# An attention kernel: the two halves of a head stacked on the contraction in the score product, and a new order on all engines

### What is the reference?

```
proj = cond @ W_ada.T + b_ada; scale, shift = split(proj)
h = layernorm(x) * (1 + scale) + shift          # x: 64 rows, 128 tokens, 1024
q = h @ Wq.T                                    # 16 heads of 64
c_kv = h @ Wkd.T                                # latent of 256
k, v = c_kv @ Wku.T, c_kv @ Wvu.T               # 4 heads of 64
q, k = rope(q), rope(k)
attn = softmax(q @ k.T / 8)                     # 4 query heads share one k head
out = x + (attn @ v) @ Wo.T
```

### What does the change do?

For one query head the high and the low part of q now stand one above the other on the 128 partitions of the contraction (`qt[:, p, j, side, :]`), for `side` 0 with the high part in the first 64, for `side` 1 with it in the last 64. `kt` has in its first 128 columns the high part of k on both halves, and in the other 128 the low part of k on the half that meets q's high part, zeros on the other. One 256-column product per head then gives two score parts, and 16 products replace 24. A group of four heads fills a pair of neighbouring banks, which all four groups of a row share: ScalarE copies the second parts to SBUF (`copy_scores`), VectorE adds the first parts from PSUM (`add_scores`), and the next group may start when the addition is done. Maxima and exponentials read SBUF. The split of q takes two instructions in place of one on ScalarE and on GpSimd, the high copy of k four in place of two. The upper half of the modulation goes from VectorE to ScalarE (`modulate_rest`). All engines and the DMA queue have another order; in the slots of ScalarE, VectorE and GpSimd below only the new order is printed.

```diff
-        qt = sb("qt", [P, PARTS, 2, 4, P], F32R)
+        qt = sb("qt", [P, 2, 4, 2, P], F32R)
...
-        kt = sb("kt", [P, PARTS, 2, 2 * P], F32R)
+        kt = sb("kt", [P, 2, 2, PARTS, P], F32R)
...
         psq = sb("psq", [P, NSQ, 2 * PER_KV, SQ])
-        A, Bk, Cb, D, E, F, G, H = (bank(f"bank_{n}") for n in "abcdefgh")
+        A, Bk, Cb, G, H = (bank(f"bank_{n}") for n in "abcgh")
+        pair = ctx.enter_context(nc.psum_tensor("bank_pair", [P, 2 * 512], F32))
         Q_BANK = (A, Bk)
-        S_BANK = (E, F, A, D)
-        def s_bank(b, e):
-            return Y_BANK[e - 2] if not again(b) and e >= 2 else S_BANK[e]
+        def heads_of(b_probs, e):
+            return b_probs[:, :, 2 * (e % 2):2 * (e % 2) + 2, :].rearrange("p h j s -> p j h s")
+
+        def pair_part(part):
+            return pair[:, :].rearrange("p (j h m s) -> p j h m s", j=2, h=2, m=PARTS)[:, :, :, part, :]
...
-            def scores(b, p):
-                if live(b):
+            def scores(b, e):
+                if live(b):
+                    p = e // 2
                     pe.wait_ge(qt_ready[p], b + 1)
                     pe.wait_ge(kt_ready, b + 1)
-                    if p == 1:
-                        pe.wait_ge(q_times_table[0], b + 1)
-                    for j in range(PER_KV):
-                        e = 2 * p + j // 2
-                        if again(b) and j % 2 == 0:
-                            pe.wait_ge(exp_done[e], b)
-                        for s, m in PASSES:
-                            mm = pe.matmul(s_bank(b, e)[:, (j % 2) * 2 * P:(j % 2 + 1) * 2 * P],
-                                           qt[:, s, p, j, :], kt[:, m, p, :],
-                                           start=((s, m) == PASSES[0]), stop=((s, m) == PASSES[-1]))
-                        if j % 2:
-                            mm.then_inc(s_done[e], 1)
+                    if e > 0:
+                        pe.wait_ge(s_added[e - 1], b + 1)
+                    elif again(b):
+                        pe.wait_ge(s_added[3], b)
+                    for r in range(4):
+                        j, side = 2 * (e % 2) + r // 2, r % 2
+                        mm = pe.matmul(pair[:, r * 2 * P:(r + 1) * 2 * P], qt[:, p, j, side, :],
+                                       kt[:, p, side, :, :].rearrange("p m s -> p (m s)"), start=True, stop=True)
+                    mm.then_inc(s_done[e], 1)
...
             def slot(i, parity):
-                if last(i - 1):
-                    q_product(i - 1, 0)
                 out_product(i - 3, 0, 0)
-                if not last(i - 1):
-                    q_product(i - 1, 0)
+                ckv_product(i)
+                scores(i - 2, 3)
+                q_product(i, 0)
                 out_product(i - 3, 0, 1)
                 out_product(i - 3, 1, 0)
                 pv_product(i - 2, 0, parity)
-                ckv_product(i)
-                out_product(i - 3, 1, 1)
                 scores(i - 1, 0)
-                q_product(i, 1)
                 kv_product(i)
                 scores(i - 1, 1)
+                out_product(i - 3, 1, 1)
+                q_product(i, 1)
+                scores(i - 1, 2)
                 pv_product(i - 2, 1, parity)
...
+            def copy_scores(b, e):
+                if live(b):
+                    p = e // 2
+                    act.wait_ge(s_done[e], b + 1)
+                    if again(b):
+                        act.wait_ge(pv_done[p], 2 * b)
+                    act.activation(heads_of(probs[p], e), pair_part(1), ACT.Copy).then_inc(s_copied[e], 1)
+
+            def modulate_rest(b):
+                if live(b):
+                    act.wait_ge(xt_loaded, 64 * (b + 1))
+                    act.wait_ge(mod_loaded, 16 * b - 16)
+                    for k in range(4, 8):
+                        h = act.activation(xt[:, :, k, :], xt[:, :, k, :], ACT.Identity, scale=mod[:, k:k + 1],
+                                           bias=mod[:, KC + k:KC + k + 1])
+                    h.then_inc(h_upper, 1)
+
...
-                        hi = act.activation(kt[rows, 0, :, side * P:(side + 1) * P]
-                                            .rearrange("d c (r a) -> d c r a", a=SQ),
-                                            ktr[rows, :, :].rearrange("d (a r) c -> d c r a", a=SQ), ACT.Copy)
+                        raw = ktr[rows, :, :].rearrange("d (a r) c -> d c r a", a=SQ)
+                        for half in range(2):
+                            place = kt[half * HEAD:(half + 1) * HEAD, :, side, 0, :]
+                            hi = act.activation(place.rearrange("d c (r a) -> d c r a", a=SQ), raw, ACT.Copy)
...
-                    act.activation(qt[:, 0, n, :, :], q_raw[:, :, :].rearrange("p t j -> p j t"), ACT.Copy
-                                   ).then_inc(qt_hi[n], 1)
+                    for side in range(2):
+                        rows = slice(side * HEAD, (side + 1) * HEAD)
+                        hi = act.activation(qt[rows, n, :, side, :], q_raw[rows, :, :].rearrange("p t j -> p j t"),
+                                            ACT.Copy)
+                    hi.then_inc(qt_hi[n], 1)
...
                     p = e // 2
                     act.wait_ge(max_ready[e], b + 1)
-                    if again(b):
-                        act.wait_ge(pv_done[p], 2 * b)
                     for r in range(4):
                         n = 4 * e + r
-                        ex = act.activation(probs[p][:, r % 2, 2 * (e % 2) + r // 2, :],
-                                            s_bank(b, e)[:, r * P:(r + 1) * P], ACT.Exp,
-                                            bias=neg_max[:, n:n + 1], accum_out=sums[:, n:n + 1])
+                        place = probs[p][:, r % 2, 2 * (e % 2) + r // 2, :]
+                        ex = act.activation(place, place, ACT.Exp, bias=neg_max[:, n:n + 1], accum_out=sums[:, n:n + 1])
                     ex.then_inc(exp_done[e], 1)
...
             def slot(i, parity):
                 exps(i - 3, 2)
+                copy_scores(i - 3, 3)
+                split_qt_hi(i - 2, 0)
                 exps(i - 3, 3)
                 split_kt_hi(i - 2)
+                split_ckvt_hi(i - 1)
+                modulate_lower(i)
+                split_qt_hi(i - 2, 1)
+                copy_scores(i - 2, 0)
+                exps(i - 2, 0)
+                copy_scores(i - 2, 1)
                 split_y_hi(i - 3, 0)
+                modulate_rest(i)
+                exps(i - 2, 1)
+                copy_v(i - 1, 1 - parity)
+                copy_scores(i - 2, 2)
+                split_y_hi(i - 3, 1)
...
+            def add_scores(b, e):
+                if live(b):
+                    dve.wait_ge(s_copied[e], b + 1)
+                    place = heads_of(probs[e // 2], e)
+                    dve.tensor_tensor(place, pair_part(0), place, ALU.add).then_inc(s_added[e], 1)
+
             def maxima(b, e):
                 if live(b):
-                    dve.wait_ge(s_done[e], b + 1)
-                    dve.tensor_reduce(neg_max[:, 4 * e:4 * e + 4], s_bank(b, e)[:, :].rearrange("p (r s) -> p r s", s=P),
-                                      AX.X, ALU.max, negate=True).then_inc(max_ready[e], 1)
+                    dve.wait_ge(s_added[e], b + 1)
+                    dve.tensor_reduce(neg_max[:, 4 * e:4 * e + 4].rearrange("p (j h) -> p j h", h=2),
+                                      heads_of(probs[e // 2], e), AX.X, ALU.max, negate=True).then_inc(max_ready[e], 1)
...
             def slot(i):
+                maxima(i - 2, 2)
+                row_stats(i + 2)
+                halves_counted(i + 2)
+                square_p(i - 2, 0)
+                split_y_lo(i - 3, 1)
+                add_scores(i - 2, 3)
+                aggregate(i + 2)
+                maxima(i - 2, 3)
+                square_ckv(i)
+                normalise(i + 2)
+                square_q(i - 1, 1)
+                invert(i - 2, 1)
+                add_residual(i - 3, 0)
+                square_x(i + 2)
+                split_kt_lo(i - 1)
+                square_p(i - 2, 1)
+                add_scores(i - 1, 0)
+                turn_k(i)
+                maxima(i - 1, 0)
+                add_scores(i - 1, 1)
+                square_k(i)
+                turn_q(i, 0)
                 maxima(i - 1, 1)
                 add_residual(i - 3, 1)
+                split_y_lo(i - 2, 0)
                 split_h_hi(i + 1)
                 square_q(i, 0)
+                invert(i - 1, 0)
                 turn_q(i, 1)
+                add_scores(i - 1, 2)
...
-                    pool.tensor_tensor(qt[:, 1, n, :, :], q_raw[:, :, :].rearrange("p t j -> p j t"),
-                                       qt[:, 0, n, :, :].bitcast(F32), ALU.subtract
-                                       ).then_inc(qt_ready[n], 1)
+                    for side, signal in ((0, qt_upper_lo[n]), (1, qt_ready[n])):
```

(271 more changed lines are left out.)

### What does the profiler show before the change?

How to read it: one execution, slowest core, us unless ns; L and a number is a source line. 1 busy time by engine, 2 the same in 40 slices (tenths; PEclk the granted TensorE clock), 3 DMA queues, 4 the chain that set the end, 5 groups by cost and what they waited for, 6 DMA issues and landing times.

```text
span 2088.3 us, 33855 instructions
## 1 busy us (share of the span) xinstructions
PE 2043.5 (98%) x10184; PEld 1630.6 (78%) x10184; DVE 1363.1 (65%) x2458; ACT 842.2 (40%) x2837; POOL 962.9 (46%) x777
## 2 busy tenths in 40 slices
PE   6799999999999999999999999999999999999998
PEld 3678878878878878878888888888888888888775
DVE  5866666666666666656656656656666666666653
ACT  2534334344344344344344343343343343343342
POOL 0544444444444444445445445445445445435432
PEclk8999999999999999999999999999999999999999
DMA  9445445445445445445445445445445455454443
GB/s 380 115 126 141 113 121 141 113 122 140 114 123 139 114 124 138 115 124 138 114 126 138 112 127 138 111 128 137 112 129 133 115 129 130 118 130 127 111 111 91
DMA packets 308324, 271.80 MB, mean 130 GB/s; under 512 B 107857, under 2 KB 271825, under 8 KB 307281
## 3 DMA queue, kind: packets, MB, share of 16 engines
q1 hardware_dynamic: 308304, 271.58, 48.9%
HBM read 86.37 MB, written 34.08 MB: 58 GB/s over the span
## 4 chain that ended last, share of the span: by engine, by line
PE 94%; DVE 2%; DMA 1%; POOL 1%; SPq 0%; issue 0%; ACT 0%; DVEq 0%; ACTq 0%; POOLq 0%
PE bank_g L389 17%; PE bank_h L389 17%; PE bank_a L389 16%; PE bank_b L389 16%; PE bank_c L389 13%; PE bank_h L477 3%; PE bank_g L477 3%; PE bank_a L461 2%; PE bank_d L461 2%; PE bank_e L461 2%; PE bank_f L461 2%; DMA ada_w<-in_w_ada 1%; SPq L240 0%; DMA xs<-in_x 0%; DVE wo L878 0%
## 5 line engine op out<-in xcount | busy, mean ns | idle before, releaser
L1076 POOL TENSOR_TENSOR q_nat<-q_nat,turned 128x512 f32<-128x512 f32 x128 | 207.1, 1618 | 632.0 <-DVE turned L768 631.9
L389 PE MATMUL bank_g<-wo,yt 128*128 128x512 f32 x1536 | 379.4, 396 | 0.0
L389 PE MATMUL bank_h<-wo,yt 128*128 128x512 f32 x1536 | 372.4, 391 | 0.0
L389 PEld LDWEIGHTS bank_g<-wo,yt 128*128 128x128 f32 x1536 | 283.4, 188 | 110.6 <-issue 51.9
L389 PE MATMUL bank_b<-wq,ht 128*128 128x512 f32 x1536 | 363.5, 392 | 3.4 <-DVE turned L768 3.4
L389 PE MATMUL bank_a<-wq,ht 128*128 128x512 f32 x1536 | 359.9, 389 | 3.4 <-ACT pb L613 3.4
L389 PEld LDWEIGHTS bank_a<-wq,ht 128*128 128x128 f32 x1536 | 288.1, 188 | 64.8 <-issue 4.7
L389 PEld LDWEIGHTS bank_b<-wq,ht 128*128 128x128 f32 x1536 | 285.4, 189 | 60.9 <-issue 3.7
L389 PEld LDWEIGHTS bank_h<-wo,yt 128*128 128x128 f32 x1536 | 284.3, 188 | 59.4 <-issue 1.6
L602 ACT ACTIVATE qt<-q_raw 128x512 fp32r<-128x512 f32 x128 | 144.8, 1131 | 442.3 <-DMA q_raw<-qsq 442.3
L389 PEld LDWEIGHTS bank_c<-wkd,ht 128*128 128x128 f32 x1536 | 191.3, 194 | 60.7 <-issue 49.5
(11 more groups left out here) (101 smaller groups left out, 2910.8 us busy)
## 6 DMA issues: line engine op xcount, KB each, us to landing
xs<-in_x SPq DMA_DIRECT2D x64, 512.0 KB, 3.9
xt<-xsq SPq DMA_DIRECT2D x256, 128.0 KB, 2.8
q_raw<-qsq SPq DMA_DIRECT2D x512, 64.0 KB, 2.1
pa<-psq SPq DMA_DIRECT2D x256, 128.0 KB, 2.6
pb<-psq SPq DMA_DIRECT2D x256, 128.0 KB, 2.7
res<-in_x SPq DMA_DIRECT2D x64, 512.0 KB, 3.5
out_y<-res SPq DMA_DIRECT2D x128, 256.0 KB, 2.8
ada_w<-in_w_ada SPq DMA_DIRECT2D x8, 1024.0 KB, 11.8
```

The costliest lines, as they stand in the source:

```text
L389: mm = pe.matmul(bank_ap, stationary(s, k), moving(m, k), start=(k == n_k[0] and (s, m) == PASSES[0]), stop=(k == n_k[1] and (s, m) == PAS ...
L1076: pool.tensor_tensor(q_nat[:, :], q_nat[:, :], turned[:, :], ALU.add).then_inc(q_added[n], 1)
```

### What were the times without the change?

| | |
|---|---|
| median of 3 runs | 2089.92 us (2089.45 to 2091.87) |
| profiled execution | 2090.1 us, span 2088.3 us |
| TensorE busy | 2043.5 us (98%), granted clock 0.993 |
| VectorE busy | 1363.1 us (65%) |
| ScalarE busy | 842.2 us (40%) |
| GpSimd busy | 962.9 us (46%) |
| chain that ended last, by engine | PE 94%, DVE 2%, DMA 1%, POOL 1% |

### What happened to the run time?

The kernel needs nearly the same time, 0.4% less.

The changed kernel took 2082.7 us (median of 5 runs, 2080.87 to 2083.66), the one before 2090.3 us (5 runs, 2089.45 to 2091.87). The ratio is 0.996, with a 95% interval of 0.9949 to 0.9971: faster by 0.4%, 7.6 us, where 33 us were forecast. The profiled execution took 2080.87 us, its span is 2079.1 us.

The account below looks back on a forecast made before the run. TensorE was taken as the limit, busy for 98% of the span. Per row 0.96 - 0.25 - 0.2 gave about 0.5 us saved, 33 us in all, hence 2056 us, range 2032 to 2086.

Parts of the forecast that it names:

- Eight score matmuls fewer: TensorE, each batch row: eight fewer score matmuls at 0.12 us each save 0.96 us, 61 us over 64 rows.
- The wait for the shared banks: TensorE between score groups 0 and 1: copy, addition and handovers take 1.6 to 1.7 us, about 0.25 us wait a row.
- The split of k: VectorE's low part of k, 2 x 1.08 us, queued just ahead of group 0: costs 0.2 us a row.
- The start: Start of the kernel, limited by VectorE and fuller after the change: taken at plus or minus a few us.
- The way to a slower kernel: In-order VectorE and ScalarE queues reach additions or k split over 1 us late every row: about 2110 us; slower, chance 0.11.

### Why the prediction had the direction and missed the size

- **Eight score matmuls fewer were priced at 0.96 us a row. Held.** With the eight put back as repeats a row took 0.89 us more (31.85 in place of 30.96); with the wait for the shared banks taken out of the changed kernel a row took 30.51 us against 31.46 before the change, 0.95 less. TensorE was busy without a gap in a row before (310.0 of 310 us), so matmuls that go shorten the row. The Trainium skill, "TensorE: Matmul & The Clock Gate", section "Back-to-back issue gap", gives columns / 2.4 + 2.5 ns as the gap of single matmuls by themselves, without their weight loads; for 256 columns that is 109 ns, an estimate by that page. The 0.11 to 0.12 us here lie at it or slightly above.

- **The wait for the shared banks was put at 0.25 us a row. It was 0.46, so this term was too small.** All groups of scores now go through one pair of banks, and the next group starts when ScalarE has copied and VectorE has added. With group 1 behind the next output product, so that 4.1 us of products and not 1.4 lay between the groups, the kernel took 2056.49 us, 26 us less than the changed one, and each row 0.46 us less. The copy (0.59 us) and the addition (0.69) were sized rightly, the whole chain, put at 1.6 to 1.7 us, somewhat low: from the start of the kv product to the next group went 1.83 us in one row and 1.70 in the next, against 1.39 for the product alone, 0.3 to 0.44 of wait. A group that had waited also took 0.54 us to the product behind it, one that had not 0.47. The idle time that the profile shows there, 0.28 us, is smaller than what the wait costs.

- **The split of k was put at 0.2 us a row on the path. It cost nothing.** Group 0 of the scores started at the pace of the product in front of it. The term rested on 2 x 1.08 us for VectorE's two instructions, but that is a mean: before, the first took 0.61 us and the second, begun while GpSimd was at work, 1.53; after, GpSimd idled there and both took about 0.62. The two errors cancelled: -0.96 + 0.25 + 0.2 = -0.51 was forecast, the profile gives -0.49, 28.6 us over 58 rows. That agreement is partly luck.

- **The start was taken at "plus or minus a few us". This step failed, and it is the main cause of the small gain.** No row or sum stood behind it, although the change gave every engine a new order. Start and end together cost about 19 us more: TensorE idled 29 us from 60 to 200 us, before the change 12. Row 5 entered at 198.7 us in place of 185.8, and 6.5 us of work had moved behind it. One wait alone, for the last split of the output weights, took 8.1 us. With the start's lists on ScalarE, VectorE and the DMA queue put in another order and every instruction kept, the kernel took 2072.61 us, 10.1 less than the changed one (7.7 between the profiled executions), and row 5 entered at 190.2. So two fifths to a half of the loss is order: splits of q and weights that could have run stood behind a copy, an addition or a load of x that waited.

- **The added work of the first rows is the smaller part.** With this work left out for two rows the kernel took 2078.36 us in the given order, 4.3 less than the changed kernel, and 2070.13 us in the reordered start, 2.5 less than with the order alone, with overlapping intervals. Both kernels first zero tiles on GpSimd and enter row 1 almost 3 us later, so the work may be worth up to 5 or 6 us. Moving the weight splits alone gave 2078.52: the first output product came 7.4 us earlier, and most of that was lost again 26 us later, where VectorE and the DMA queue had both stood for the next x and ScalarE's copy of the scores stood behind a split of q. In this start several chains are nearly of the same length, and a single repair returned less than its wait.

- **TensorE's clock adds to it.** The granted clock from 60 to 200 us was 0.88 after and 0.98 before. After 6.6 us of idle time the six kv matmuls of row 1 took 2.76 us, where six take 1.55 in the steady rows, and the granted clock from 73 to 77 us was 0.50: TensorE was at 1.2 and not at 2.4 GHz. The Trainium skill, "TensorE: Matmul & The Clock Gate", section "What's actually happening", has these two levels and the lower one after idling, and the trace agrees. Added up over the products that took longer than their like in the steady rows, the lower clock cost about 10 us of this start and about 3 of the one before, an estimate from these rows. 17 us of idle time and 7 of clock make 24; some 4 us come off, as each row that the start holds has eight score matmuls fewer, and about 20 are left, near the 19 that were read. So the lower clock is about a third of the loss, and it followed the idle stretches.

- **The way to a slower kernel**, additions or the split of k over 1 us late in every row, did not come: the rows show no such wait.

What stays open: of the about 19 us some 3 to 9 are neither in the order that was tried nor in the added work of rows 0 and 1. Other orders of the start, and the added work of rows 2 and 3, were not tried, and which of the moves in the reordered start brought how much was not taken apart.

### What carries over to other kernels?

A gain per row and a loss in the start are two sums. Where a change rewrites the order of all engines, write the start out step by step as carefully as a row: at 64 rows a start that is 19 us longer costs 0.3 us a row. And when a group of banks is shared, count from the starts of the products around the wait, not from the idle time that the profile shows, and put more work than that chain between the two groups. Look at single instructions, too, before a mean goes into a sum: 2 x 1.08 us was 0.61 and 1.53.

### What was not expected of the hardware?

- VectorE's low part of k, 64x256 elements in both kernels, took 1083 ns in the mean before and 629 after. Of the 128 instructions before, 62 took 0.62 us in the mean and 66 took 1.51; after, 127 took 0.62 and one 1.23. So the new layout didn't make it faster. Before, every long one began while a GpSimd instruction ran and every short one while none did; the one long one after began so too. Three short ones after also did, so not every GpSimd instruction holds VectorE up, and no run here changed GpSimd's order alone.
- Splitting q in two halves of 64 partitions cost the full price twice: 1613 ns for each half on GpSimd where all 128 partitions had taken 1556, and 1127 against 1131 on ScalarE.
